# Shared keys of a multi-head attention in two alternating tiles instead of a tile and its copy

### Which function is being tuned?

```python
nq  = _rms(x @ w_cq, g_qnorm)
q   = concat([q_nope, q_rope])                    # 16 heads
ckv = _rms(x @ w_ckv, g_kvnorm)                   # 32 latent columns, the same for all heads
k_nope = ckv @ w_dk_nope ;  v1 = ckv @ w_dv
k_rope = _rope(x @ w_krope / N_HEAD, cos, sin)    # 64 columns, the same for all heads
k1 = concat([k_nope, broadcast(k_rope)])
a1 = _attn(q, k1, v1, causal=True)                # shared keys
a2 = _attn(q, ks, vs, causal=False)               # 32 selected tokens
a3 = _attn(q, kw, vw, causal=True)                # keys of each head (k3T in the kernel)
out = (g0 * a1 + g1 * a2 + g2 * a3) @ w_proj
x = x + out ;  x = x + ffn(_layernorm(x))         # 64 experts
```

### What does the change do?

The two tiles `k1n` and `k1T` become two tiles `k1n[0]` and `k1n[1]` of the same size. The keys of batch b are evicted to `k1n[b % 2]`, and the scores and the values' product read them there. The copy and its semaphore are gone, and the first scores of a batch wait for the eviction instead. The expert stage, which used `k1T` as one of three buffers, uses `k1n[1]`.

```diff
-        k1n = sb("k1n", [P, T])
-        k1T = sb("k1T", [P, T])
+        k1n = [sb("k1n%d" % i, [P, T]) for i in range(2)]
...
-        hT = [silu[0], silu[1], k1T[:]]
+        hT = [silu[0], silu[1], k1n[1][:]]
...
             def k1_out(pb):
                 act.wait_ge(pe_k1.sem, pe_k1.at(pb, 1))
-                act.activation(k1n[:], side, ACT.Copy, scale=k1s[:]).then_inc(act_k1.sem, 1)
+                act.activation(k1n[pb % 2][:], side, ACT.Copy, scale=k1s[:]).then_inc(act_k1.sem, 1)
...
-            def shared_keys(batch):
-                act.wait_ge(act_k1.sem, act_k1.at(batch, 1))
-                act.activation(k1T[:], k1n[:], ACT.Copy).then_inc(k1T_ready.sem, 1)
...
-                    if u == NU - 1 and g == NG - 1 and not last:
-                        act.wait_ge(scored.sem, scored.at(it, NU))
-                        shared_keys(b + 1)
                     exponentials(it, u, first and g == 0)
...
             k1_out(0)
-            shared_keys(0)
...
             def v1_in(S, gn, batch):
                 pe.wait_ge(act_k1.sem, act_k1.at(batch, 1))
-                    mm = pe.matmul(side[:, tile(t)], k1n[0:KVL, tile(t)], wdv[...])
+                    mm = pe.matmul(side[:, tile(t)], k1n[batch % 2][0:KVL, tile(t)], wdv[...])
...
             def scores(it, b, g, u, first):
                     if g == 0:
-                        pe.wait_ge(k1T_ready.sem, k1T_ready.at(b, 1))
+                        pe.wait_ge(act_k1.sem, act_k1.at(b, 1))
...
-                for a, keys in ((0, k1T), (1, k3T[:, par, h])):
+                for a, keys in ((0, k1n[b % 2]), (1, k3T[:, par, h])):
```

More of the change, by code:

```diff
@@ L305, in build @@
         roots_ready, nq_ready, k1_summed = flag("roots_ready"), flag("nq_ready"), flag("k1_summed")
-        pe_nq, act_nq, pe_k1, act_k1, k1T_ready = (flag("pe_nq"), flag("act_nq"), flag("pe_k1"), flag("act_k1"),
-                                                   flag("k1T_ready"))
+        pe_nq, act_nq, pe_k1, act_k1 = flag("pe_nq"), flag("act_nq"), flag("pe_k1"), flag("act_k1")
         pe_imp, imp_read, key_row, pe_key, sel_ready = (flag("pe_imp"), flag("imp_read"), flag("key_row"),
@@ L949, in v1_in @@
                 for t in range(TT):
-                    mm = pe.matmul(side[:, tile(t)], k1n[0:KVL, tile(t)], wdv[:, gn * HPG * VD:(gn + 1) * HPG * VD],
+                    mm = pe.matmul(side[:, tile(t)], k1n[batch % 2][0:KVL, tile(t)], wdv[:, gn * HPG * VD:(gn + 1) * HPG * VD],
                                    start=True, stop=True)
```

### What did one profiled run look like?

One profiled execution on the slowest core, in us unless ns is written; L12 is line 12 of the kernel. 1 busy time (PEld: TensorE's weight loads), 2 busy tenths in 40 slices (PEclk: granted clock), 3 DMA queues, 4 the chain that ended last, 5 costly groups with the idle time before them and its releaser, 6 DMA issues.

```text
span 2270.8 us, 44128 instructions
## 1 busy us (share of the span) xinstructions
PE 2136.8 (94%) x15928; PEld 1468.9 (65%) x15928; DVE 1731.9 (76%) x3911; ACT 1346.2 (59%) x3492; POOL 1084.8 (48%) x875
## 2 busy tenths in 40 slices
PE   4799999999999999999999999999999989997999
PEld 3567666666666666666666666676666644442898
DVE  3457767986898689868886888688878759948665
ACT  2466666666666666666666666666666658774000
POOL 1245445544554455445544544445544447875100
PEclk9799999999999999999999999999999999999999
DMA  4000000000000000000000000000000143432875
GB/s 113 1 1 1 1 1 8 1 1 8 4 1 4 6 4 1 4 6 4 1 4 6 4 1 4 6 4 2 3 8 1 57 116 154 167 157 84 269 227 163
DMA packets 35110, 91.40 MB, mean 40 GB/s; under 512 B 6032, under 2 KB 11792, under 8 KB 34640
## 3 DMA queue, kind: packets, MB, share of 16 engines
q1 hardware_dynamic: 20592, 51.57, 7.4%
q10 hardware_dynamic: 14304, 37.03, 4.2%
HBM read 47.43 MB, written 39.58 MB: 38 GB/s over the span
## 4 chain that ended last, share of the span: by engine, by line
PE 57%; DVE 24%; ACT 7%; issue 7%; POOL 4%; DMA 0%; SPq 0%; DVEq 0%; ACTq 0%; POOLq 0%
PE banks L1011 11%; PE banks L1029 9%; PE banks L1047 5%; ACT prob L664 5%; PE banks L1384 4%; DVE nmax L1554 4%; PE banks L1304 3%; PE banks L1310 3%; POOL prob L465 3%; PE banks L922 3%; PE banks L926 2%; DVE ra L1437 2%; PE banks L933 2%; DVE pTe L1573 2%; PE banks L972 1%
## 5 line engine op out<-in xcount | busy, mean ns | idle before, releaser
L465 POOL TENSOR_TENSOR prob<-prob,rec 128x768 f32<-128x768 f32 (+3 forms) x480 | 625.3, 1303 | 551.4 <-DVE rec L1563 551.3
L664 ACT ACTIVATE prob<-banks,nmax 128x384 f32<-128x384 f32 (+3 forms) x960 | 508.0, 537 | 213.2 <-DVE nmax L1554 211.8
L1554 DVE TENSOR_REDUCE nmax<-banks 128x2 f32<-128x768 f32 (+3 forms) x512 | 417.3, 815 | 92.3 <-PE banks L1011 90.5
L1029 PEld LDWEIGHTS banks<-cst,prob 128*128 128x128 f32 x2496 | 289.1, 141 | 191.1 <-issue 118.6
L1029 PE MATMUL banks<-cst,prob 128*128 128x128 f32 x2496 | 355.7, 274 | 26.5 <-POOL prob L465 24.4
L1011 PE MATMUL banks<-k1T,qT 128*128 128x128 f32 (+3 forms) x1024 | 374.7, 448 | 0.0
L1011 PE MATMUL banks<-k3T,qT 128*128 128x128 f32 (+3 forms) x1024 | 360.1, 433 | 0.0
L471 POOL TENSOR_TENSOR qk<-ra,rb 128x512 f32<-128x512 f32 x128 | 173.0, 1352 | 197.1 <-DVE rb L1439 197.1
L1011 PEld LDWEIGHTS banks<-k3T,qT 128*128 128x128 f32 x1024 | 185.0, 191 | 101.6 <-issue 61.2
L1563 DVE RECIPROCAL rec<-den 128x2 f32<-128x2 f32 x512 | 81.3, 159 | 202.6 <-ACT prob L664 181.3
L664 ACT ACTIVATION_READ_ACCUMULATOR prob<-banks,nmax 128x1 f32 x960 | 195.2, 203 | 0.0
(11 more groups left out here) (302 smaller groups left out, 4088.8 us busy)
## 6 DMA issues: line engine op xcount, KB each, us to landing
hidden_dram<-v ACTq DMA_DIRECT2D x32, 512.0 KB, 2.6
hidden_dram<-pTo ACTq DMA_DIRECT2D x32, 512.0 KB, 2.6
qk<-hidden_dram SPq DMA_DIRECT2D x22, 512.0 KB, 4.4
k3T<-hidden_dram SPq DMA_DIRECT2D x22, 512.0 KB, 3.8
pTo<-hidden_dram SPq DMA_DIRECT2D x20, 512.0 KB, 4.2
x2dram<-attT SPq DMA_DIRECT2D x8, 256.0 KB, 2.0
wide<-in_w_up SPq DMA_DIRECT2D x1, 1024.0 KB, 4.9
wide<-in_w_gt SPq DMA_DIRECT2D x1, 1024.0 KB, 7.6
```

Of the source, the lines that this page charges most:

```text
L465: pool.tensor_tensor(p, p, rec[:, u % 2].unsqueeze(2).to_broadcast([P, 2, span(u)]), ALU.mult)\
L664: ins = act.activation(probs(u)[:, a], score_tiles(u)[:, a], ACT.Exp, bias=nmax[:, u % 2, a:a + 1], accum_out=den[:, u % 2, a:a + 1])
L1029: mm = pe.transpose(turn_tiles(u)[:, a, tile(kb)], probs(u)[:, a, tile(kb)], ident)
L1554: dve.tensor_reduce(nmax[:, u % 2], score_tiles(u), AX.X, ALU.max, negate=True).then_inc(maxed.sem, 1)
```

### How long did it take before?

| | before |
|---|---|
| median of 3 runs (lowest to highest) | 2273.2 us (2271.25 to 2274.66) |
| the profiled execution: its time / its span | 2272.98 us / 2270.8 us |
| TensorE (PE) busy | 2136.8 us, 94% |
| VectorE (DVE) busy | 1731.9 us, 76% |
| ScalarE (ACT) busy | 1346.2 us, 59% |
| GpSimd (POOL) busy | 1084.8 us, 48% |
| chain that ended last, by engine | PE 57%, DVE 24%, ACT 7%, issue 7%, POOL 4% |
| granted TensorE clock, mean | 0.991 |
| the copy at L591 | 8 times, 621/621/630 ns (min/median/max) |

### What was expected?

The prediction took TensorE, 94% busy, to bound the attention. Seven batch changes at 1.0 us gave 7 us, of which 6 us was kept: 2273.2 - 6 = 2267.2 us, range 2264.5 to 2270.7 us.

### What happened to the run time?

Change in run time: -0.31%.

| | before | after |
|---|---|---|
| median of 11 runs (lowest to highest) | 2273.36 us (2271.25 to 2275.78) | 2266.19 us (2264.88 to 2269.11) |
| ratio to before, 95% interval | | 0.9969 [0.9961, 0.9978] |
| the profiled execution: its time / its span | 2272.98 / 2270.8 us | 2264.93 / 2262.0 us |
| TensorE (PE) busy | 2136.8 us | 2139.8 us |
| ScalarE (ACT) busy, instructions | 1346.2 us, 3492 | 1339.4 us, 3484 |

The kernel became 7.2 us faster, 0.31%. ScalarE has eight instructions fewer, and TensorE does the same 15928 products.

A forecast was written before the change was run, and what follows sets the result against it.

The forecast's parts named there:

- The hole of 1.24 us is TensorE waiting for the copy: At the seven batch changes, the 1.24 us issue hole is TensorE held until ScalarE's copy ends, though free earlier.
- The copy is on the path twice: At a batch change the copy delays the first scores and, through ScalarE's last exponentials and p2T's eviction, the projection at L926.
- GpSimd's scaling is done before TensorE wants it: At the batch change GpSimd's scaling ends at 1634.77 us, before TensorE would want it with the copy gone.
- The size, 1.0 us for each of seven places: Without a copy L926 starts 3.10 us after L986, against 4.13 us: 1.0 us at each batch change, 7 us in all.
- ScalarE's shift of 0.6 us, 4 us in all, as the lower bound: At the seven batch changes ScalarE comes about 0.6 us sooner, which gives a gain of at least 4 us.
- 6 us kept of 7, since VectorE may swallow a part: Further on in a batch, VectorE, a quarter of the chain, may swallow part, so 6 us of 7 us is counted.
- Nothing for the eighth copy, ahead of batch 0: Removing the copy ahead of batch 0 is counted as gaining nothing.
- The way to a slower kernel: TensorE's earlier start moves VectorE's sort against the maxima; a group waits about 1 us longer, seven times: 2276 us, chance 0.03.

### Why was the prediction right?

The forecast was 2267.2 us (2264.5 to 2270.7), and 2266.19 us was measured, 7.2 us less than before. The forecast counted 1.0 us for each of seven changes of batch and took 1 us off. Of those, 6.7 us come from the seven places where one batch follows another: there the copy of the shared keys on ScalarE cost 0.96 us each, as the difference of seven batch periods in the two traces, 1559.36 and 1552.62 us, shows. That is the main cause. With the copy and TensorE's wait for it put back, while the keys stayed in two alternating tiles, the kernel took 2271.62 us, 0.9998 of before, and a change of batch cost 0.98 us more than after. The kernel before took 2272.47 us beside it. So copy and wait account for all of what the boundaries gained, and the placing of the keys for nothing outside that ratio's interval (0.9989 to 1.0007, that is 2.5 us less to 1.6 us more).

Point by point:

- **The hole of 1.24 us is TensorE waiting for the copy.** This held, but the copy's own time was the smaller part of the wait's price. After the change the first scores follow the transposes of p2 without a gap, and with two copies in place of one the hole grew to 1.76 us. With no copy, but a wait for the ScalarE instruction ahead of it (the eviction of a transposed tile, 1.02 us), TensorE still stood idle for 0.87 us, and 0.66 us of the 1.03 us at the next k projection were still lost. The rest, 0.37 us, came with the copy. Before that eviction ScalarE had been idle for 2.04 us, and the last scores, all that the copy had to wait for, ended at 1632.39 us, 0.91 us before the eviction began. From these rows a copy of 0.62 us put one place earlier would have ended at about 1633.0 us, ahead of the first scores, without a second tile. That is an estimate; no run tried it.
- **The copy is on the path twice.** The copy delays both TensorE and ScalarE, but the two paths run side by side and only the later one counts, so this step held only in part. The k projection in the first unit of a batch needs TensorE to come free and needs ScalarE to have evicted p2T, the transposed probabilities of the attention over the selected tokens. Before the change TensorE's path was the later one: p2T was out 0.55 us ahead of the projection. The first scores come 1.84 - 0.43 = 1.41 us sooner after the change, but the projection only 1.03 us, because p2T takes over as the last wait once the copy is gone (TensorE stood idle for it for 0.21 us). The copy alone, which delays ScalarE, cost 0.57 us a batch more than after, and that kernel took 2269.09 us; the wait for the eviction ahead of the copy's place alone, which delays TensorE, cost 0.62 us, and that kernel took 2268.72 us (the kernel before took 2272.47 us beside both). To drop the wait and leave the copy wins 0.98 - 0.57 = 0.41 us a batch.
- **GpSimd's scaling is done before TensorE wants it.** This held, by 0.20 us: after the change the scaling ended at 1627.86 us, and TensorE began the transposes that read its result at 1628.06 us, with no idle time before them.
- **The size, 1.0 us for each of seven places.** It was read from a change of group that has no copy, 3.10 us from one of TensorE's instructions to another against 4.13 us at the change of batch. After the change the distance is 3.10 us, or 3.11 us, at all seven. The periods show 0.96 us. Of the 1.03 us, 0.10 us is lost again in the projection itself, which takes 0.91 us in place of 0.81 us: before, its weight load began at 1637.12 us, 0.11 us ahead of its first product, and now both wait for p2T and begin together.
- **ScalarE's shift of 0.6 us, 4 us in all, as the lower bound.** It was 0.53 to 0.57 us. Instructions that follow one another on ScalarE overlap: the copy lasts 0.62 us and the next begins 0.52 us after its start. The Trainium skill ("ScalarE: Activation LUTs", section "What ACT_TABLE_LOAD costs") states that back-to-back activations overlap by about 93 ns, and 186 ns plus 0.833 ns per element for one with immediate scale and bias; by that an estimate for 512 elements is 0.61 us. The trace agrees, with 0.62 us and an overlap of 0.10 us.
- **6 us kept of 7, since VectorE may swallow a part.** This is the one step that missed, by its size. The term for VectorE was to be 1 us and was nothing: the stretch from group 1 to group 3 of batch 7 took 106.19 us before and 106.16 us after, and each of the seven periods kept its 0.93 to 1.00 us. VectorE holds a quarter of the chain, in the attention too, and yet all that follows came earlier by nearly the same time. The likely reason is that VectorE works on what TensorE and ScalarE hand it; no run tests this by itself.
- **Nothing for the eighth copy, ahead of batch 0.** Not settled. The time at which group 1 of batch 0 evicts p2T varied from 130.21 to 133.84 us over six kernels, and the kernel with two copies there (131.02 us) was ahead of before with one (131.91 us). What that copy costs is smaller than this scatter. The 0.4 us between 6.7 us at the boundaries and 7.2 us in the medians has no shown cause either. It lies within the interval, 5.0 to 8.9 us by the ratios 0.9978 and 0.9961, and the part of the program behind the last eviction of p2T alone took from 470.89 to 473.87 us in the profiled executions.
- **The way to a slower kernel**, that the sort on VectorE comes to lie badly against the maxima, did not occur in any of the periods. Its 2276 us does not follow from its own terms either: with 7 us won and seven waits of 1 us lost the time would not change, and 2276 us comes out only if no more than 4 us are won.

### What carries over to other kernels?

A boundary that differs from another only by the suspected instruction gives the price of that instruction straight from the trace: here 4.13 us against 3.10 us, and 3.10 us is what came. A wait on the path is worth what remains once the next wait takes over, so look for the instruction at which the two paths meet and price each path to it on its own. The later path sets the time, and such prices do not add up (0.57 and 0.62 us here, 0.98 us together). When an engine waits for an instruction, look also at what stands ahead of it in its engine's order: here that cost TensorE 0.66 us of the 1.03 us, more than the copy itself. A gain at a boundary can be kept nearly in full, as here, even if another engine is busy 76% of the time and has a quarter of the chain.

### What did the runs show of the hardware?

In the attention the engines keep step to hundredths of a microsecond: the stretch of 106 us in the last batch is 106.16 to 106.20 us in all six kernels, and a change that costs 0.57 us at a boundary does so at all seven, between 0.53 and 0.60 us. The times of single runs of one kernel scatter over 2 to 6 us, and the stretch behind the last eviction of p2T (the rest of the last group and the expert stage) differs by 3 us between six profiled executions, so the periods of one trace settled what the medians alone could not.
